# A kernel of attention and routed experts: a hidden chunk of the shared expert one step earlier in the last groups, VectorE's choice of experts at the end of each step

### Which function is being tuned?

```python
x = x + attention(layernorm(x), ctx)      # q = x Wq, k and v = ctx Wkv, causal softmax, Wout
xf = layernorm(x).reshape(-1, 512)
probs = softmax(xf @ gate_w.T)
top_p, top_i = top_k(probs, 2)
y = sum over the two e in top_i: top_p[e] * (silu(xf @ fc1[e].T) * (xf @ fc2[e].T)) @ proj[e].T
shared = (silu(xf @ shared_fc1.T) * (xf @ shared_fc2.T)) @ shared_proj.T
out = x + y + sigmoid(xf @ shared_gate_w.T) * shared
```

### What was edited?

In every group the transposes of the normalised rows (`normT`) move from bank 5 to bank 7, and the attention output (`outT`) from 7 to 5. In group 8 the transposes of the last probabilities and the last output use banks 0 to 3 and 0, counted by two semaphores of their own. `hidden0(0)` is issued at the end of step (7, 3), every further `hidden0(c + 1)` a step earlier than before, ahead of `normT` and the router, and `project0(c)` closes step c. The loads of its weights are issued ahead of the stores of the step. GpSimd puts `rows` ahead of `sum_chosen`. VectorE makes its choice pieces in groups 6 and 7 where it makes them in all groups before: the first behind the statistics, the second at the end of the step. In the tail `chunk0` moves from behind the step to behind `aT_lo`, and the copy of the logits to its end.

```diff
--- before.py
+++ after.py
@@ -50,8 +50,8 @@
     TURNS += [((_j, "value", 0), 0, 4)]
-    TURNS += [((_j, "probsT", k), 1, (7, 5, 4, 6)[k]) for k in range(4)]
-    TURNS += [((_j, "normT", 0), "norm", 5), ((_j, "outT", 0), 1, 7),
+    TURNS += [((_j, "probsT", k), "out", (7, 5, 4, 6)[k]) for k in range(4)]
+    TURNS += [((_j, "normT", 0), "norm", 7), ((_j, "outT", 0), "out", 5),
               *([((_j, "rank", 0), "rank", 7)] if _j == 2 else []),
@@ -75,6 +75,8 @@
             return g >= self.batches // TB
+        if lag == "out":
+            return self.there(g, j, 1) and g < self.batches // TB
         if lag in ("norm", "norm_tail"):
...
@@ -484,12 +486,33 @@
 
+        LAST_BANK, LAST_TURN = {"probsT": (0, 1, 2, 3), "outT": (0,)}, {"probsT": (1, 2, 3, 4), "outT": (5,)}
+
+        def in_last(g, stage):
+
+            return g == NG and stage in LAST_BANK
+
+        def bank_of(g, stage, part=0):
+            return LAST_BANK[stage][part] if in_last(g, stage) else turns.bank(stage, part)
+
+        def filled_of(g, stage, part=0):
+            return S["last_filled"] if in_last(g, stage) else filled[turns.bank(stage, part)]
+
+        def emptied_of(g, stage, part=0):
+            return S["last_emptied"] if in_last(g, stage) else emptied[turns.bank(stage, part)]
+
         def wait_filled(eng, g, j, stage, part=0):
 
+            if in_last(g, stage):
+                eng.wait_ge(S["last_filled"], LAST_TURN[stage][part])
+                return
             eng.wait_ge(filled[turns.bank(stage, part)], nth(g, j, stage, part))
...
 
+            if in_last(g, stage):
+                eng.wait_ge(S["last_emptied"], LAST_TURN[stage][part])
+                return
             eng.wait_ge(emptied[turns.bank(stage, part)], nth(g, j, stage, part))
@@ -616,6 +639,8 @@
                         sp.dma_start(n0_in[j % 2], normedT_dram[:, j, 0:ST]).then_inc(n0_loaded[j % 2], 16)
+                    if g >= NG:
+                        tail_loads(g, j)
                     if j == 1 and before(g, NG - 1):
@@ -633,8 +658,6 @@
                                      xn2T[:, (j + 1) % 2, :, :]).then_inc(xn2T_stored[(j + 1) % 2], 16)
-                    if isinstance(g, int) and g >= NG:
-                        tail_loads(g, j)
                     if there(g, j, -2 * TB - 2):
@@ -887,8 +910,8 @@
                     pe.wait_ge(S["n0_split"], KC)
-                    wait_emptied(pe, NG, 0, "probsT", 1)
-                    wait_emptied(pe, NG, 0, "outT")
+                    wait_emptied(pe, NG - 1, TB - 1, "normT")
+                    wait_emptied(pe, NG - 1, TB - 1, "outT")
                 for half, (b, filled_0, emptied_0) in enumerate(((5, h1_filled, h1_emptied), (7, h2_filled, h2_emptied))):
@@ -901,7 +924,9 @@
                 if c == 0:
-                    pe.wait_ge(S["exp_done"], 2 * NB)
+                    for i in range(KC):
+                        wait_emptied(pe, NG, 0, "probsT", i)
+                    wait_emptied(pe, NG, 0, "outT")
                 w_hi, w_lo = pj0_hi[:, c % 3, :], pj0_lo[:, c % 3, :]
@@ -955,11 +980,11 @@
                     for i in range(4):
-                        b = take(g, j, "probsT", i)
+                        b = bank_of(g, "probsT", i) if in_last(g, "probsT") else take(g, j, "probsT", i)
                         for r in range(4):
...
                                               probs[:, (j + 1) % 2, 4 * r + i, :], ident[0:SEQ, 0:SEQ])
-                        mm.then_inc(filled[b], 1)
+                        mm.then_inc(filled_of(g, "probsT", i), 1)
                 def normT():
@@ -974,14 +999,14 @@
                     wait_emptied(pe, g, j - 1, "value")
-                    b = take(g, j, "outT")
+                    b = bank_of(g, "outT") if in_last(g, "outT") else take(g, j, "outT")
                     for m in range(KC):
...
                                            probsT[:, h, :], start=True, stop=True)
-                    mm.then_inc(filled[b], 1)
+                    mm.then_inc(filled_of(g, "outT"), 1)
                 def proj():
@@ -994,14 +1019,13 @@
                 proj()
-                if is_late(g, 0):
-                    normT()
                 if is_late(g, -1) and j == 2:
...
                 if is_late(g, 0):
-                    hidden0(first_chunk(g, j))
+                    hidden0(first_chunk(g, j) + 1)
+                    normT()
                 if there(g, j, 3):
@@ -1015,26 +1039,29 @@
                 next_front(g, j)
+                if g == NG - 1 and j == TB - 1:
+                    hidden0(0)
 
...
                     step(g, j)
-                    if is_late(g, 0) and first_chunk(g, j):
-                        project0(first_chunk(g, j) - 1)
+                    if is_late(g, 0):
+                        project0(first_chunk(g, j))
 
...
             for c in TAIL_CHUNKS:
-                hidden0(c)
                 if c == TAIL_CHUNKS[0]:
...
                     mm.then_inc(S["table_step"], 1)
-                project0(c - 1)
+                if c + 1 < SC:
+                    hidden0(c + 1)
+                    project0(c)
 
@@ -1223,7 +1250,7 @@
                             wait_filled(act, g, j - 1, "proj")
-                        b = turns.bank("outT")
+                        b = bank_of(g, "outT")
                         wait_filled(act, g, j, "outT")
@@ -1234,9 +1261,9 @@
                         for i in range(4):
-                            b = turns.bank("probsT", i)
+                            b = bank_of(g, "probsT", i)
                             wait_filled(act, g, j, "probsT", i)
-                            act.activation(probsT[:, 4 * i:4 * i + 4, :].rearrange("s h q -> s (h q)"), bank(b, SEQ, GT), ACT.Copy).then_inc(emptied[b], 1)
+                            act.activation(probsT[:, 4 * i:4 * i + 4, :].rearrange("s h q -> s (h q)"), bank(b, SEQ, GT), ACT.Copy).then_inc(emptied_of(g, "probsT", i), 1)
 
@@ -1496,10 +1523,10 @@
                         split_context(2 * g + 2, g, 1)
+                    if there(g, j, 3) and t - 3 >= FROM:
+                        rows(t - 3)
                     if j == 2 and routes(g):
                         sum_chosen(g - 1)
-                    if there(g, j, 3) and t - 3 >= FROM:
-                        rows(t - 3)
                     if 3 <= g < NG + 1:
@@ -1711,8 +1738,6 @@
                         dve.tensor_scalar(minus_max[:, 2 * i:2 * i + 2, :], smax[:, 2 * i:2 * i + 2, :], rs1[:, j % 2, 1:2], -1.0, ALU.mult, ALU.mult).then_inc(S["max_made"], 1)
-                if is_late(g) and (g == NG - 1 or (g == NG and j == 0)):
-                    choices(*((g, j - 1) if j else (g - 1, TB - 1)))
                 if is_late(g, 2) and not is_late(g) and j:
@@ -1723,17 +1748,24 @@
                     stats1(t + 1)
-                if not is_late(g, 2) or (j < TB - 1 and not is_late(g)):
+                if not is_late(g, 0):
                     pieces(g, j, 0)
...
 
-                    b = turns.bank("outT")
+                    b = bank_of(g, "outT")
                     dve.wait_ge(S["attnT_hi_made"], t)
...
                     dve.tensor_tensor(aT_lo[:, (j + 1) % 2, :, :].rearrange("p k s -> p (k s)"), bank(b, P, GT),
-                                      hi.bitcast(F32), ALU.subtract).then_inc(emptied[b], 1)
+                                      hi.bitcast(F32), ALU.subtract).then_inc(emptied_of(g, "outT"), 1)
+                if is_late(g, 0):
+                    if g == NG + 1 and j == 2:
+                        logits_out(g, j)
+                        table_first()
+                    if first_chunk(g, j) == 0:
+                        pj0_low(0)
+                    chunk0(first_chunk(g, j))
                 if there(g, j, 2):
@@ -1755,7 +1787,11 @@
                     choices(g, j)
-                elif not is_late(g, 2) or (j < TB - 1 and not is_late(g)):
+                    if not (g == NG + 1 and j == 2):
+                        logits_out(g, j)
+                    if g == NG and j == 2:
+                        route_z(g)
+                else:
                     pieces(g, j, 1)
@@ -1906,23 +1942,16 @@
 
-            def chunk0(c, g=None, j=None):
-                if g == NG + 1 and j == 2:
-                    logits_out(g, j)
-                    table_first()
+            def chunk0(c):
                 if c + 1 < SC:
...
                     table_third()
-                if g is not None and not (g == NG + 1 and j == 2):
-                    logits_out(g, j)
                 at_least(dve, S["hs0_split"], c)
...
                 dve.tensor_tensor(h_0[:, :], bank(7), silu_0[:, :], ALU.mult).then_inc(h2_emptied, 1)
-                if g == NG and j == 2:
-                    route_z(g)
                 dve.wait_ge(S["hs0_hi_made"], c + 1)
@@ -1933,12 +1962,8 @@
                         route_z(g)
-                    if isinstance(g, int) and g >= NG:
-                        if g == NG and j == 0:
-                            pj0_low(0)
```

(7 more changed lines are left out.)

### What does the profiler show before the change?

One profiled execution on the slowest core, in us unless ns is written; L12 is line 12 of the kernel. 1 busy time (PEld: TensorE's weight loads), 2 busy tenths in 40 slices (PEclk: granted clock), 3 DMA queues, 4 the chain that ended last, 5 costly groups with the idle time before them and its releaser, 6 DMA issues.

```text
span 1511.3 us, 28047 instructions
## 1 busy us (share of the span) xinstructions
PE 1477.5 (98%) x9928; PEld 1256.4 (83%) x9928; DVE 894.0 (59%) x1453; ACT 653.0 (43%) x1833; POOL 617.5 (41%) x513
## 2 busy tenths in 40 slices
PE   7999999999789999999999999999999999999999
PEld 7888888887568899999999999887888888888887
DVE  6778888887555587876877867455223232233322
ACT  6999999998653323323323323332112121111211
POOL 3344566666343387685865864102101102011010
PEclk9999999999799999999999999999999999999999
DMA  6243445443155588867877765462303022030210
GB/s 232 80 118 117 124 114 133 125 120 93 52 132 117 155 324 323 270 254 262 284 249 267 267 221 179 167 216 86 97 15 112 28 69 63 8 111 28 64 48 28
DMA packets 102903, 217.42 MB, mean 144 GB/s; under 512 B 43696, under 2 KB 48816, under 8 KB 98064
## 3 DMA queue, kind: packets, MB, share of 16 engines
q1 hardware_dynamic: 91184, 184.71, 37.5%
q0 software_dynamic: 11616, 31.35, 7.1%
HBM read 168.86 MB, written 47.17 MB: 143 GB/s over the span
## 4 chain that ended last, share of the span: by engine, by line
PE 91%; ACT 4%; DVE 2%; DMA 1%; issue 1%; POOL 1%; POOLq 0%; SPq 0%; DVEq 0%; ACTq 0%
PE psum L827 64%; PE psum L1145 11%; PE psum L960 4%; ACT probs L1258 3%; PE psum L951 2%; PE psum L910 2%; PE psum L1047 2%; PE psum L982 2%; PE psum L1071 1%; PE psum L1012 1%; PE psum L969 1%; PE psum L941 1%; ACT probsT L1239 0%; DMA wkv_raw<-in_wkv 0%; POOL xn L1475 0%
## 5 line engine op out<-in xcount | busy, mean ns | idle before, releaser
L1582 POOL DMA_INDIRECT routed<-expert_out_dram,slot_b x56 | 56.8, 1014 | 478.0 <-DVE slot_b L2043 327.5
L2061 DVE TENSOR_TENSOR h_s<-psum,silu_s 128x512 f32<-128x512 f32 x66 | 45.6, 691 | 298.5 <-PE psum L827 298.5
L1258 ACT ACTIVATE probs<-psum,minus_max,rs 112x112 f32<-112x112 f32 x512 | 220.5, 482 | 2.2 <-DVE minus_max L1713 2.0
L827 PE MATMUL psum<-nT_hi,ws_hi 128*128 128x512 f32 x528 | 208.8, 395 | 3.1 <-DVE nT_lo L1984 2.8
L827 PE MATMUL psum<-nT_lo,ws_hi 128*128 128x512 f32 x528 | 208.6, 395 | 0.0
L827 PE MATMUL psum<-nT_hi,ws_lo 128*128 128x512 f32 x528 | 208.6, 395 | 0.0
L1554 POOL DMA_INDIRECT xg<-normed_dram,tile_ids x63 | 150.4, 2388 | 35.7 <-DMA tile_ids<-lists_dram 12.8
L827 PE MATMUL psum<-wj_hi,gT_hi 128*128 128x352 f32 x504 | 162.8, 323 | 0.0
L827 PE MATMUL psum<-wj_hi,gT_lo 128*128 128x352 f32 x504 | 162.3, 322 | 0.0
L827 PE MATMUL psum<-wj_lo,gT_hi 128*128 128x352 f32 x504 | 161.8, 321 | 0.0
L1372 ACT ACTIVATE silu_s<-psum 128x512 f32<-128x512 f32 x66 | 39.5, 598 | 241.3 <-PE psum L827 241.3
(11 more groups left out here) (252 smaller groups left out, 3534.2 us busy)
## 6 DMA issues: line engine op xcount, KB each, us to landing
wj_raw<-in_w_experts SPq DMA_DIRECT2D x35, 1408.0 KB, 6.6
wj_raw<-in_w_experts SPq DMA_DIRECT2D x35, 768.0 KB, 5.9
wj_raw<-in_w_shared SPq DMA_DIRECT2D x22, 768.0 KB, 5.8
expert_out_dram<-y_c SPq DMA_DIRECT2D x63, 256.0 KB, 3.2
base<-x_dram SPq DMA_DIRECT2D x8, 1024.0 KB, 5.8
xT_raw<-in_xT SPq DMA_DIRECT2D x32, 224.0 KB, 4.7
x_in<-in_x SPq DMA_DIRECT2D x32, 224.0 KB, 4.3
x_res<-in_x SPq DMA_DIRECT2D x32, 224.0 KB, 3.0
```

The lines of the kernel that those rows point to most:

```text
L827: mm = pe.matmul(out_ap, u, v, start=(n == 0), stop=(n == last))
L1258: done = act.activation(probs[:, j % 2, 4 * r + m, :], psum[0:SEQ, r, m * SEQ:(m + 1) * SEQ], ACT.Exp, bias=minus_max[:, r, m:m + 1], scal ...
L1582: pool.indirect_dma_start(out=routed[:, b % 2, c, :], out_offset=None, in_=expert_out_dram, in_offset=bass.IndirectOffsetOnAxis(ap=slot_b[ ...
L2061: dve.tensor_tensor(h_s[:, :], bank(b), silu_s[:, :], ALU.mult).then_inc(emptied_b[b], 1)
```

### What were the times without the change?

| what | before |
|---|---|
| time, median of 3 runs (us) | 1514.23 (1508.57 to 1515.4) |
| the profiled execution: its time, its span (us) | 1513.03, 1511.3 |
| TensorE busy | 1477.5 us, 98% of the span |
| VectorE, ScalarE, GpSimd busy (us) | 894.0, 653.0, 617.5 |
| chain that ended last | PE 91%, ACT 4%, DVE 2% |

### What was predicted before the run?

TensorE was taken to wait on others almost only at the end of the attention phase. About 14 us gained (6.9, 4.8, and 2.5 of clock), less 5 at the router and 2 at the gather, left 7: 1507 us, range 1498 to 1516.

### Faster or slower?

| what | before | after |
|---|---|---|
| time, median of 5 runs each (us) | 1510.79 (1508.57 to 1515.4) | 1523.59 (1522.79 to 1524.91) |
| the profiled execution's span (us) | 1511.3 | 1523.2 |
| TensorE busy (us) | 1477.5 | 1478.1 |

What follows compares the result with a forecast made beforehand.

Steps and rivals of the forecast that it cites:

- The wait of 6.9 us for the normalised rows: End of attention phase: rows issued first and choice made earlier remove most of TensorE's 6.9 us; clock gives 2.5 back.
- The second wait, 4.8 us: End of attention phase: TensorE's long wait for the probabilities is filled by the first hidden chunk, 5.46 us; 4.8 go.
- The router waits in seven steps, about 5 us: Tail steps: router directly follows the transposes, so TensorE waits for VectorE's copy, some 0.75 us each, about 5 us lost.
- Sum at the ranks of the last group: Gains of about 14 us at the end of attention, less about 5 us given back at the router in the tail.
- The margin at the first gather: Last routing to gathered tokens: one chunk less, some 8 us, spends the 8.4 us from issue to use; 1 to 2 wait.
- The strongest way to the other side: Query products wait for `aT_lo`, 0.45 us in 24 steps, 11 us; with longer gather stall 1520 us; slower by over 0.5%: 0.09.

Runs made afterwards that it cites:

- the first part alone: The kernel before with only `rows` ahead of `sum_chosen` and the choices of groups 6 and 7 behind the statistics and at step end: 1503.30 us, ratio 0.9928.

### Why was the prediction wrong?

The forecast was 1507 us, range 1498 to 1516; the changed kernel took 1523.6 us, 12.8 us more than the kernel before.

The main cause of the 12.8 us: in the last step of the tail VectorE computes the places of the last routed tokens (`place`) behind the hidden chunk of that step instead of ahead of it. The places wait for a matrix product that they don't need, the scatters, the tile ids and the first gather follow them, and TensorE waited 10.0 us for gathered tokens for which the kernel before never waited. With that order alone put back the changed kernel took 1510.9 instead of 1523.6 us; with that order alone put into the kernel before, it took 1522.2 against 1512.9 us. A second cause acts through the same chain: the low parts of that chunk's weights are made too late, so TensorE waits 5.6 us for them and the places wait for its product. With these weights alone made earlier the changed kernel took 1516.8 us, with both 1507.6 us.

Point by point:

- *The wait of 6.9 us for the normalised rows goes, with some clock: right.* The changed kernel went from 1.1 to 10.5 us ahead within two steps of group 7. With this part alone the kernel took 1503.3 against 1512.9 us, 9.6 us less; the forecast had 6.9 and 2.5 for it. That kernel had both the normalised rows ahead of the sum and the earlier choice of experts, and which of them did it was not tried.
- *The second wait, 4.8 us, is filled by a hidden chunk: right where it stood, and worth nothing by the ranks of the last group and at the end.* The wait fell to 0.9 us. But at these ranks the changed kernel's lead was 10.1 us, that of the kernel with the first part alone 10.3 us. With both orders of VectorE mended the changed kernel took 1507.6 us, above the 1503.3 us of the kernel that has the first part alone: its tail has 10.6 us of small waits (router, `silu`, `h`, probabilities, low part of the attention output) where that kernel had 6.8 us, all for probabilities. Which of these outweighs the filled gap was not tried.
- *The router waits in seven steps, about 5 us: direction right, size too large.* The trace shows 2.7 us in three waits of 0.9, not seven of 0.75. Other new waits, which the sum did not have, come to 3.2 us ahead of the ranks: 1.4 us for the low part of the attention output, 1.0 us for ScalarE's probabilities, 0.8 us for `silu`.
- *Sum at the ranks of the last group: right, in part by luck.* TensorE was 10.1 us ahead there, one chunk counted; 14 less 5 had been forecast. More than half of what was given back came from waits that the 5 did not stand for, and traces of kernels with the same order up to there differ by 3 to 4 us.
- *The margin at the first gather is spent and 1 to 2 us of wait are left: this step failed.* The waits were 10.0 us there and 5.6 us on the way, with 2.9 us for the product that ran behind the latter at a lower clock. With both orders mended there was no wait for the gather at all, though the chunk was gone from the tail there too, and with the places alone moved in the kernel before, every chunk in its place, there was one of 8.9 us; so the wait was not the price of the chunk, as the step had it, but of VectorE's order. Three things were wrong in it. First, it took the time from the last routing to the first gather as given, though the diff moved two things into it: `place` behind VectorE's part of the last hidden chunk of the steps (`chunk0(7)`), and the low weights of the product `hidden0(7)` behind the long run of table operations (`table_first`), where TensorE now needs them at once. The slots came 6.3 us later though the ranks came 1.8 us earlier. Second, it read the 8.4 us between the first gather's issue and its use as margin; the gather was under way for most of it: gathers took 5.3 to 7.8 us to land in the kernel before, and the first one 9.0 us in the changed kernel. Third, the chain got longer as it got later: 15.8 us from the last scatter to the first gather instead of 13.8.
- *The strongest way to the other side, query products waiting for the output transposes in bank 5, some 11 us: it did not happen.* At VectorE's addition to x for the 28th of the 32 sequences the changed kernel was 1.1 us ahead; from 80 to 350 us TensorE waited 0.6 us for `aT_lo`. The kernel got slower by another way than the rival named.

On the long landing: in the changed kernel the last scatter was issued at 513.30 us, 0.4 us behind a load of 1.4 MB of weights, and took 12.14 us to land; with that load issued later it took 6.31 us. The Trainium skill, DMA: Bandwidth & Descriptors, section Queues, rings and completion order, says that each DMA engine takes turns between the queues that have work for it, a packet at a time. By that a small transfer could pass a large one of another queue. This trace does not show it: the load itself took 12.7 us, and the two landed 0.2 us apart (525.6 and 525.4 us). The load was slowed as well: with the places put back ahead of the chunk it was issued behind the last scatter and took 5.8 us. What each does to the other was not taken apart. The time did not follow, as the load that was moved then ended last itself: 1522.6 us.

### What carries over to other kernels?

When work is moved on an engine that runs in order, follow the operations that pass behind it, above all a short chain that leads through scatters and gathers: here six operations of a fifth of a microsecond each, put behind one product, cost 9.3 us in one kernel and 12.7 us in the other. The distance between a transfer's issue and its use is no margin until its landing is taken off. And a gain at one place is judged at the next point where a second chain joins: ahead by 10.1 us at the ranks, TensorE was behind by 8.3 us at the first gathered tokens.

### What did the runs show of the hardware?

TensorE's clock fell behind both new waits: the granted clock was 0.83 from 480 to 500 us, and 0.79 from 520 to 540 us, means over stretches with both of its levels: it was 0.50 from 493 to 497 us and 1.00 from 500 to 520 us. The kernel after, by stretch (columns as in the table before; the granted clock is the third from the end):

```profile
480.00:500.00 20.00, 14.42 (x56) 11.62 (x55) 8.70 (x26) 4.13 (x7) 0.20 (x1) 0.83 0.29 71
500.00:520.00 20.00, 20.00 (x90) 16.02 (x89) 12.83 (x39) 6.13 (x9) 7.98 (x8) 1.00 0.54 58
520.00:540.00 20.00, 9.98 (x44) 8.01 (x43) 4.38 (x3) 4.23 (x4) 5.00 (x3) 0.79 0.61 215
```

A wait thus costs more than its length: behind the 5.6 us a product of 24 matmuls took 2.9 us more than before, and behind the 10.0 us the 12 matmuls of the last projection took 3.93 us where others took 2.76. The Trainium skill (TensorE: Matmul & The Clock Gate, Part 1) gives two states of the clock, 1.2 and 2.4 GHz; the levels of 0.50 and 1.00 agree with it.

The issue of eight scatters by GpSimd takes about 1.25 us each (504.54, then 505.80), so the last is 8.8 us behind the first; that span was 8.7 to 9.6 us in every kernel, so it makes the chain from the slots to the gather long but is no part of the loss.
